# Attention scores from halves of queries and keys, batches written out, and one eviction moved, in a two-layer graph transformer

## What was changed

Four things change. (1) All 16 batches of the attention layers are written out, with no loop. (2) Queries and keys are kept as an fp32r high half (ScalarE) and a low half (VectorE, which subtracts the high half from the PSUM bank); the bank is released only after the second. (3) A score tile becomes three accumulated fp32r products, term by term over the tiles of a set; the small products of the last layer's sum check are split in the same way. (4) In the last layer ScalarE evicts the first transpose of the slot before its first exponential instead of behind it.

```diff
+        q_t, k_t = (sb(n, [P, NT, N], F32R if split else F32) for n in ("q_t", "k_t"))
+        q_l, k_l = (sb("q_l", [P, NT, N], F32R), sb("k_l", [P, NT, N], F32R)) if split else (None, None)
...
-        def loops(eng, batch):
-            batch(0, 0)
-            batch(1, 1)
-            with eng.Fori(1, B // 2 - 1) as r:
-                batch(r * 2, 0)
-                batch(r * 2 + 1, 1)
-            batch(B - 2, 0)
-            batch(B - 1, 1)
+        def loops(batch):
+            for i in range(B):
+                batch(i, i % 2)
...
+                pool.tensor_scalar(out=k_sums[:, g, 0], in0=head_mask[:], scalar1=k_sum[:, g:g + 1], scalar2=1.0,
+                                   op0=ALU.mult, op1=ALU.mult).then_inc(k_sum_hi, 1)
+                pool.wait_ge(k_sum_hi, b * (2 * NT) + (2 * g + 2))
+                pool.tensor_tensor(out=k_sums[:, g, 1], in0=k_masked_f[:, g], in1=k_sums[:, g, 0],
+                                   op=ALU.subtract).then_inc(k_masked, 1)
...
+                    if old and L.between:
+                        transposed_out(b, n, 0)
                     if s < NU:
                         exp_of(i, s, 0)
-                    if old:
+                    if old and not L.between:
                         transposed_out(b, n, 0)
...
+            def qk_tile(b, g, which, bank):
+                dve.wait_ge(qk_hi, b * (2 * NT) + (2 * g + which + 1))
+                low, high = (k_l, k_t) if which else (q_l, q_t)
+                if L.rms:
+                    dve.scalar_tensor_tensor(out=low[:, g], in0=bank, scalar=(bk if which else bq)[:, g:g + 1],
+                                             in1=high[:, g], op0=ALU.add, op1=ALU.subtract).then_inc(qk_done, 1)
+                else:
+                    dve.tensor_tensor(out=low[:, g], in0=bank, in1=high[:, g], op=ALU.subtract).then_inc(qk_done, 1)
...
-                    last = pe.matmul(bank[:, t * G:(t + 1) * G], q_t[:, g, t * P:(t + 1) * P], k_sums[:, g],
-                                     start=True, stop=True)
+                    pe.matmul(bank[:, t * G:(t + 1) * G], q_t[:, g, toks], k_sums[:, g, 0], start=True, stop=False)
+                    pe.matmul(bank[:, t * G:(t + 1) * G], q_t[:, g, toks], k_sums[:, g, 1], start=False, stop=False)
+                    last = pe.matmul(bank[:, t * G:(t + 1) * G], q_l[:, g, toks], k_sums[:, g, 0], start=False, stop=True)
...
-                    for k in range(each * G, (each + 1) * G):
-                        _, t, j = L.at(n, k)
-                        rows = slice(j * RS, j * RS + dh)
-                        last = pe.matmul(sc[:, k], q_t[rows, g, t * P:(t + 1) * P], k_t[rows, g], start=True, stop=True)
+                    terms = [(q_t, k_t), (q_t, k_l), (q_l, k_t)] if split else [(q_t, k_t)]
+                    for term, (q_side, k_side) in enumerate(terms):
+                        for k in range(each * G, (each + 1) * G):
+                            _, t, j = L.at(n, k)
+                            rows = slice(j * RS, j * RS + dh)
+                            last = pe.matmul(sc[:, k], q_side[rows, g, t * P:(t + 1) * P], k_side[rows, g],
+                                             start=(term == 0), stop=(term == len(terms) - 1))
```

More of the change, by code:

```diff
@@ L99, in attention_layer @@
         at_h, at_l = sb("at_h", [P, M3, N], F32R), sb("at_l", [P, M3, N], F32R)
-        q_t, k_t = sb("q_t", [P, NT, N]), sb("k_t", [P, NT, N])
+        split = True
+        q_t, k_t = (sb(n, [P, NT, N], F32R if split else F32) for n in ("q_t", "k_t"))
+        q_l, k_l = (sb("q_l", [P, NT, N], F32R), sb("k_l", [P, NT, N], F32R)) if split else (None, None)
         v_t = [sb(f"v{b}", [P, QT, H, RS]) for b in range(2)]
@@ L112, in attention_layer @@
             row_keep, head_mask = sb("row_keep", [P, 2, 4]), sb("head_mask", [P, G])
-            k_sum, k_sums = sb("k_sum", [P, NT]), sb("k_sums", [P, NT, G])
+            k_sum, k_masked_f = sb("k_sum", [P, NT]), sb("k_masked_f", [P, NT, G])
+            k_sums = sb("k_sums", [P, NT, 2, G], F32R)
             adj_nsum, sum_nonzero = sb("adj_nsum", [P, QT]), sb("sum_nonzero", [P, NT, QT, G])
@@ L122, in attention_layer @@
         x_full, xt_hi, xt_lo = sem("x_full"), sem("xt_hi"), sem("xt_lo")
-        qk_full, qk_done, v_full, v_done = sem("qk_full"), sem("qk_done"), sem("v_full"), sem("v_done")
+        qk_full, qk_hi, qk_done, v_full, v_done = (sem(n) for n in ("qk_full", "qk_hi", "qk_done", "v_full", "v_done"))
+        k_sum_hi = sem("k_sum_hi")
         k_masked, z_full, z_done, adj_summed = sem("k_masked"), sem("z_full"), sem("z_done"), sem("adj_summed")
@@ L236, in batch @@
                     sp.dma_start(y[:], x_t[i]).then_inc(y_loaded, 16)
-            loops(sp, batch)
+            loops(batch)
             sp.wait_ge(y_ready, B * QT)
@@ L257, in mask_k @@
                 pool.sem_inc(norm_begun, 1)
-                pool.tensor_scalar(out=k_sums[:, g], in0=head_mask[:], scalar1=k_sum[:, g:g + 1], scalar2=1.0,
-                                   op0=ALU.mult, op1=ALU.mult).then_inc(k_masked, 1)
+                pool.tensor_scalar(out=k_masked_f[:, g], in0=head_mask[:], scalar1=k_sum[:, g:g + 1], scalar2=1.0,
+                                   op0=ALU.mult, op1=ALU.mult).then_inc(k_sum_hi, 1)
+                pool.tensor_scalar(out=k_sums[:, g, 0], in0=head_mask[:], scalar1=k_sum[:, g:g + 1], scalar2=1.0,
+                                   op0=ALU.mult, op1=ALU.mult).then_inc(k_sum_hi, 1)
+                pool.wait_ge(k_sum_hi, b * (2 * NT) + (2 * g + 2))
+                pool.tensor_tensor(out=k_sums[:, g, 1], in0=k_masked_f[:, g], in1=k_sums[:, g, 0],
+                                   op=ALU.subtract).then_inc(k_masked, 1)
             def scale_probs(i, n):
@@ L311, in _ @@
                     mask_k(0, g)
-            loops(pool, batch)
+            loops(batch)
             pow_of(B - 1)
@@ L334, in qk_tile @@
                         act.wait_ge(z_full, b * NT - NT + (g + 1))
+                done = qk_hi if split else qk_done
                 if L.rms:
                     act.activation((k_t if which else q_t)[:, g], bank, ACT.Identity,
-                                   bias=(bk if which else bq)[:, g:g + 1]).then_inc(qk_done, 1)
+                                   bias=(bk if which else bq)[:, g:g + 1]).then_inc(done, 1)
                 elif which:
-                    act.activation(k_t[:, g], bank, ACT.Copy, accum_out=k_sum[:, g:g + 1]).then_inc(qk_done, 1)
+                    act.activation(k_t[:, g], bank, ACT.Copy, accum_out=k_sum[:, g:g + 1]).then_inc(done, 1)
                 else:
-                    act.activation(q_t[:, g], bank, ACT.Copy).then_inc(qk_done, 1)
+                    act.activation(q_t[:, g], bank, ACT.Copy).then_inc(done, 1)
             def adj_sums(b, par):
@@ L437, in _ @@
                 adj_sums(0, 0)
-            loops(act, batch)
+            loops(batch)
             if L.rms:
@@ L543, in filler @@
                         x_tile(b, n, bank((kind, n, s)))
+                    if kind in ("q", "k") and split:
+                        qk_tile(b, n, 1 if kind == "k" else 0, bank((kind, n, s)))
                     if kind == "v":
@@ L580, in _ @@
                 x_tile(0, d, rb[:, d % 2])
+            if split:
+                if L.rms:
+                    dve.wait_ge(w_hi, 3)
+                for g in range(NT - 1):
+                    for which in range(2):
+                        qk_tile(0, g, which, rb[:, early("k" if which else "q", g) % 2])
             dve.wait_ge(const_in, 16 * n_const)
@@ L589, in _ @@
                     z_tile(0, n, rb[:, early(kind, n) % 2])
-            loops(dve, batch)
+            loops(batch)
             for part in L.stats["finish_order"]:
@@ L667, in z_tile @@
                 for t in range(QT):
-                    last = pe.matmul(bank[:, t * G:(t + 1) * G], q_t[:, g, t * P:(t + 1) * P], k_sums[:, g],
-                                     start=True, stop=True)
+                    toks = slice(t * P, (t + 1) * P)
+                    pe.matmul(bank[:, t * G:(t + 1) * G], q_t[:, g, toks], k_sums[:, g, 0], start=True, stop=False)
+                    pe.matmul(bank[:, t * G:(t + 1) * G], q_t[:, g, toks], k_sums[:, g, 1], start=False, stop=False)
+                    last = pe.matmul(bank[:, t * G:(t + 1) * G], q_l[:, g, toks], k_sums[:, g, 0], start=False, stop=True)
                 last.then_inc(z_full, 1)
@@ L764, in _ @@
             pe.wait_ge(w_lo, 4)
-            loops(pe, batch)
+            loops(batch)
 def feed_forward_layer(nc, a, x, w, ident_d, out):
```

## The program it belongs to

```python
# layer 0: 8 heads of 48
q, k, v = split_heads(x @ wq + bq), split_heads(x @ wk + bk), split_heads(x @ wv + bv)
attn = softmax(q @ k.T * 48**-0.5 + adj)
x1 = rmsnorm(x + (attn @ v) @ wo + bo, alpha1, gamma1)
x1 = rmsnorm(x1 + silu(x1 @ w1 + b1) @ w2 + b2, alpha2, gamma2)
x = layernorm(x + x1)
# layer 1: 12 heads of 32
scores = q @ k.T * 384**-0.5 + (adj + adj)
scores = where(any(scores != 0, axis=-1), scores, -inf)
out = layernorm(x + nan_to_num(softmax(scores)) @ v @ Wo.T + bo)
```

## Where the time went without the edit

| | |
|---|---|
| median of 3 runs (lowest, highest) | 3706.02 us (3703.58, 3709.6) |
| profiled execution, its span | 3716.6 us, 3714.8 us |
| TensorE matmul busy | 3437.4 us, 93% |
| VectorE, ScalarE, GpSimd busy | 54%, 58%, 37% |
| mean granted TensorE clock | 0.975 |
| score products (L690), busy | 484.8 us, 2560 instructions |
| sum check products (L668), busy | 47.2 us, 384 instructions |
| VectorE low half of a 128x256 context (L509) | 424 ns |
| ScalarE exponential 128x512 (L355) | 717 ns, 1280 times |
| ScalarE eviction of a transpose (L364) | 585 ns, 960 times |

### Its profile

How to read it: one execution, slowest core, us unless ns; L and a number is a source line. 1 busy time by engine, 2 the same in 40 slices (tenths; PEclk the granted TensorE clock), 3 DMA queues, 4 the chain that set the end, 5 groups by cost and what they waited for, 6 DMA issues and landing times. The chain is left out here.

```text
span 3714.8 us, 73689 instructions
## 1 busy us (share of the span) xinstructions
PE 3437.4 (93%) x22304; PEld 2576.3 (69%) x22304; DVE 2013.7 (54%) x5674; ACT 2169.8 (58%) x5133; POOL 1390.0 (37%) x1722
## 2 busy tenths in 40 slices
PE   7999999999999969999999996999898989889996
PEld 5776767676677658888888884666666666666664
DVE  3544545454455535555555554666565656556664
ACT  4565656565556634444444444777666767666775
POOL 2343333343333420101110112455555555555555
PEclk9999999999999979999999998999999999999998
DMA  2021111111111031111111112011111111111100
GB/s 96 13 75 39 38 39 38 38 47 65 40 38 38 18 118 43 51 63 64 51 59 59 68 43 96 13 38 48 38 55 38 39 39 42 39 47 39 38 18 27
DMA packets 103353, 175.74 MB, mean 47 GB/s; under 512 B 4288, under 2 KB 83392, under 8 KB 102976
## 3 DMA queue, kind: packets, MB, share of 16 engines
q1 hardware_dynamic: 102976, 171.21, 13.5%
HBM read 120.86 MB, written 37.75 MB: 43 GB/s over the span
## 5 line engine op out<-in xcount | busy, mean ns | idle before, releaser
L355 ACT ACTIVATE a_probs<-a_neg_s,a_neg_max 128x512 f32<-128x512 f32 x1280 | 914.0, 717 | 633.8 <-DVE a_neg_max L482 633.8
L482 DVE CUSTOM_DVE_ANT_0 a_neg_s<-a_sc,a_adj 128x512 f32<-128x512 f32 x1280 | 808.3, 686 | 264.2 <-PE a_sc L690 214.3
L701 PEld LDWEIGHTS a_tp<-a_ident,a_probs 128*128 128x128 f32 x5120 | 567.7, 143 | 428.8 <-issue 234.2
L701 PE MATMUL a_tp<-a_ident,a_probs 128*128 128x128 f32 x5120 | 741.8, 282 | 108.0 <-ACT a_pt L364 77.3
L269 POOL TENSOR_SCALAR a_probs<-a_probs,a_row_inv,a_row_keep 128x512 f32<-128x512 f32 x768 | 582.3, 768 | 641.6 <-DVE a_row_inv L495 641.6
L364 ACT ACTIVATE a_pt<-a_tp 128x512 f32<-128x512 f32 x960 | 561.3, 585 | 173.3 <-PE a_tp L701 173.1
L269 POOL TENSOR_SCALAR a_probs<-a_probs,a_row_inv 128x512 f32<-128x512 f32 x512 | 351.6, 702 | 775.9 <-DVE a_row_inv L495 775.8
L690 PE MATMUL a_sc<-a_k_t,a_q_t 32*128 32x512 f32 (+1 forms) x2560 | 484.8, 645 | 31.1 <-issue 30.5
L713 PE MATMUL a_rb<-a_pt,a_v 128*32 128x256 f32 (+1 forms) x5120 | 448.2, 393 | 2.4 <-ACT a_pt L364 1.5
L713 PEld LDWEIGHTS a_rb<-a_pt,a_v 128*32 128x32 f32 (+1 forms) x5120 | 230.4, 123 | 230.0 <-issue 127.0
L894 ACT ACTIVATE ff_tanh<-ff_ring,ff_b_half 128x512 f32<-128x512 f32 x192 | 132.2, 689 | 413.0 <-PE ff_ring L1039 413.0
(11 more groups left out here) (106 smaller groups left out, 5735.9 us busy)
## 6 DMA issues: line engine op xcount, KB each, us to landing
a_adj<-in_adj_dram SPq DMA_DIRECT2D x32, 1024.0 KB, 7.9
a_x_in<-in_x_dram SPq DMA_DIRECT2D x16, 768.0 KB, 6.1
a_y<-in_x_dram SPq DMA_DIRECT2D x16, 768.0 KB, 4.8
attended_dram<-a_y SPq DMA_DIRECT2D x16, 768.0 KB, 3.6
ff_a_in<-attended_dram SPq DMA_DIRECT2D x16, 768.0 KB, 4.5
ff_a_res<-ff_a_in SPq DMA_DIRECT2D x16, 768.0 KB, 3.5
ff_x_res<-in_x_dram SPq DMA_DIRECT2D x16, 768.0 KB, 4.5
layer_dram<-ff_y SPq DMA_DIRECT2D x16, 768.0 KB, 3.6
```

The source lines that it names most:

```text
L355: act.activation(probs[:, (4 * n + k) % PR], neg_s[:, (4 * n + k) % NR], ACT.Exp, scale=-1.0, bias=neg_max[:, n % 2, k:k + 1], accum_out=r ...
L482: dve.tensor_tensor_reduce(out=neg_s[:, (4 * n + k) % NR], in0=sc[:, k], in1=adj_sb[par][:, t], scale=-L.adj_factor, scalar=3.0e38, op0=AL ...
L701: last = pe.transpose(tp[:, k % 2, c * P:(c + 1) * P], probs[:, (4 * n + k) % PR, c * P:(c + 1) * P], ident[:])
```

## Timing with the edit

The kernel now needs 3.1% less time.

The changed kernel takes 3593.32 us (3591.51 to 3599.76); the kernel before, run beside it, 3707.81 us. The ratio is 0.9691 (95% interval 0.9668 to 0.9714): 114 us less, 3.1%. The profiled execution's span fell from 3714.8 to 3590.9 us.

A forecast was written before the change was run, and what follows sets the result against it. The prediction took TensorE, busy 93% of the span, to bound both attention layers. It summed 35 (layer 0 scores) + 35 (last-layer scores) + 30 (loops) + 15 (eviction) - 5 (low halves) = 110 us, about 3595 us, range 3520 to 3660.

The forecast's parts named there:

- Turns of the loops: Attention layers: ten waits for issue ahead of a slot's scores, 30.5 us, go with the loops; 30 us gained.
- Scores in layer 0: A slot's four score tiles in layer 0 take 1.64 us instead of 1.91; 35 us gained over 128 slots.
- The 0.1 us a set: Score sets of both attention layers: an estimated 0.1 us for weight loads, added to about 0.72 us for three terms.
- Scores in the last layer: A slot's score tiles in the last layer take 0.82 to 0.94 us instead of 1.07; about 35 us gained.
- The step that failed: VectorE, half idle: 224 low halves of about 0.7 us each hold an `rb` bank longer, charged at 5 us.
- Sum check: The sum check, 47.2 us on TensorE, was left as it is, with no gain or cost in the sum.
- The eviction: Last layer: evicting earlier saves perhaps 15 us of the 77.3 us that transposes wait for ScalarE's evictions.
- The way to the other side: Scores: fp32r products on different row groups do not run side by side; time near 4150 us; slower given 0.13.

## Looking back

### Why the prediction came out right, and which of its terms did not

The forecast was 3595 us, and 3593.3 us were measured, but three of its terms were wrong by 35 to 83 us each and cancelled: that the number fits is luck. What the runs show, added one after the other: writing the batches out takes the kernel from 3707.5 to 3631.4 us (-76), the earlier eviction from there to 3581.7 (-50), and the split of scores and sum check from there to 3593.3 (+12). The main cause of the gain is the loops, then the eviction order; the split into three terms, on which 70 of the forecast 110 us rested, is a small net loss.

- **Turns of the loops, forecast 30 us, measured 76** (75 when the loops are put back into the changed kernel). The mechanism was right and the size wrong: the wait list gives only the idle time ahead of the first scores, 30.5 us over ten turns. In the last layer a turn leaves TensorE idle for up to 4.31 us, and the granted clock reads 0.50 for several us, where scores take 2.02 us instead of 1.07. Batches with a turn were 5.2 us longer in layer 0 and about 8.3 us in the last layer; five turns in each layer make 67 us. The mean granted clock of the whole span rose from 0.975 to 0.985 when the batches were written out: 2.5% of 3714.8 us less 1.5% of 3627.8 us is, as an estimate, 93 - 54 = 39 us of full clock, which with the 30.5 us idle makes about 70. The rest was not taken apart. In the stall TensorE's sequencer stands in the branch of the loop, with a median of 4.3 us; on each of the other engines that branch takes under 0.1 us. The instruction queues moved 4.53 MB before and 3.67 MB with the batches written out alone, so the loops fetched more, not less. The Trainium skill, "Runtime: NRT & Kernel Launch", section "Instruction fetch mechanics", says that a taken branch whose target isn't in the fetched window stalls until its page is fetched; the long branch agrees, but no run here separates fetch from other causes of the stall.
- **Scores in layer 0, forecast 35 us, measured 37** (1305.8 to 1268.3 us for the stage). Right: a slot's scores went from 1.91 to 1.58 us, and the low halves found room on VectorE. The 0.1 us a set that the forecast added for weight loads had no row behind it; a set of three terms takes 0.79 us in layer 0 and 0.91 in the last layer, beside 3 x 0.233 = 0.70.
- **Scores in the last layer, forecast 35 us gained; scores and sum check together, measured 48 us lost** with the earlier eviction (1367.7 to 1416.2 us) and 55 lost without it. The products are shorter as forecast, 0.91 us a slot instead of 1.07, 192 x 0.16 = 31 us. The step that failed is that the low halves, new work on a half-idle VectorE, cost only 5 us, for holding a PSUM bank longer. In the last layer TensorE's wait list names no bank held by a low half; the cost came through VectorE's own queue. VectorE's waits for scores there fell from 81.3 us to 17.0 with the split: its slack ahead of the step that adds adj and takes the row maxima was eaten, and the exponentials and evictions behind that step come later. Leaving the low halves out after the first batch, in the old order, brought these waits from 22.5 back to 91.8 us, and 35 of the stage's 55 us with them.
- **Sum check, put at nothing because it was left as it is**: the change splits it too, and that was not free. Its tile went from eight fp32 instructions in about 0.9 us (2685.94 to 2686.83 in the trace of before) to twelve products in 1.41 us; 48 tiles x 0.5 = 24 us, most of what the shorter scores save. With the check cut to one term the kernel took 3555.5 us, 38 less. Split scores beside the old check were not run.
- **The eviction, forecast 15 us, measured 50** without the split and 58 with it. The guess took its ceiling from TensorE's listed waits for evictions, 77.3 us, which hold only part of the cost: they fell by just 13 us (58.3 to 45.3) while the stage fell by 50. Counting from row start to row start over four steady batches, the stretch put down to transposes fell from 24.6 to 22.3 us a batch as well, since short stalls between the transposes of a group are drawn inside it; with the listed waits, 2.55 to 1.90 us, that is 3.0 of the 3.3 us by which a batch shrank. In the last layer ScalarE's waits for the row maxima ahead of its exponentials fell from 330 to 20 us: the eviction no longer stands behind that wait.
- The way to the other side, products that no longer run side by side, did not occur.

How the last layer's loss of 48 us divides under the new order can be read from row start to row start in the same way, over four steady batches without the split and with it (length; TensorE's busy us and instructions; granted clock; DMA share; GB/s):

```profile
2556.92:2884.83 327.91, 310.86 (x2569) 1.00 0.13 43
2531.38:2872.66 341.28, 318.93 (x2816) 0.96 0.12 42
```

A batch grew from 82.0 to 85.3 us. Scores took 1.65 us less, the sum check 1.44 more, the listed waits for evictions 1.90 more (1.90 to 3.80), the transposes 1.23 and the products of probabilities and values 0.93 more; all else 0.5 less. Transposes and products with the values are the same in both kernels, and the granted clock of the two stretches differs, 1.00 and 0.96. So the sum check takes back most of what the shorter scores save, and the loss is the later evictions and the slower transposes and products, where lower clock and short stalls are not told apart. What lowers the clock stays open: with the check cut to one term four such batches still read 0.97.

### What to carry to other kernels

A sum that comes out right is no proof of its terms: time the parts alone, above all in a change that bundles several. Price a loop turn by comparing the length of batches with and without one, not by the idle row at the turn, since the clock behind it is lost too. On an in-order engine a cheap operation that is ready should not stand behind one that waits for a longer chain; and work moved to an engine with idle time costs what it delays, so look at what stands right behind it in that engine's queue before calling it free.

### What the hardware showed that was not expected

- Products of only four columns start 0.11 us apart (the sum check), against 0.23 us for 512 columns: 128 times fewer columns take half the time, so splitting a tiny product in three is not a tiny cost.
- The granted clock fell to 0.50 inside a stage as well as at turns. In the changed kernel TensorE was idle for 0.76 us ahead of 2780.04, then ran four transposes, the twelve four-column products of a sum check tile and the scores of a slot; the clock reads 1.00 up to 2782, 0.63 in the us behind it and 0.50 from 2783 to 2789. There eight transposes took 1.97 us instead of 1.09, and the products with the values 3.55 instead of 1.93.
